# An image tower with a routed expert layer: the last token tiles leave the token stage, the rings of the final sums grow from five to eight, and slots are reordered

### What does this kernel compute?

```python
# x: (32, 256, 64, 64); patches of 4x4 pixels; 8 heads; 256 channels; 8 experts
def tokenizer(x):
    reduce_feats = x.mean((3, 5))                    # one mean per patch: 32 x 256 tokens
    q = ln(reduce_feats) @ Wq.T
    kv = ln(pixels) @ Wkv.T                          # 16 pixels of each patch
    attn = softmax(einsum('bhpd,bhpnd->bhpn', q * scale, k))
    aggre = einsum('bhpn,bhpnd->bhpd', attn, v)
    return reduce_feats + aggre @ proj_w.T + proj_b
h = concatenate([cls_tok, tokenizer(x)], axis=1)     # 32 x 257 tokens
# recurrence over the 32 images
h = h + scan(lambda s, xt: tanh(xt @ W_ih.T + b + s @ W_hh.T), layernorm(h))
# experts on n = layernorm(h): top 2 of 8 by softmax(n @ router.T)
out = n
for e in range(8):
    out = out + combine[:, e] * (gelu(n @ w1[e] + b1[e]) @ w2[e] + b2[e])
return h + out
```

### Which lines change?

1. The slots end at k = 66 instead of 68. The last unit and the class tokens (tiles 63 and 64) get their layer norm, logits and stores in the first steps of the expert stage; the buffers that this needs stay allocated through both stages, and the wait for all base and row stores at the end of the token stage goes.
2. The four pieces of weight splitting (fp32 into two fp16 halves), which ran in slots 65 to 68, run in slots 63, 64 and 65.
3. The first five tile loads of the expert stage are issued in slot 66, into the memory of `xc0`.
4. The rings of the finals (`y1`, `y2`, `hb`, `fin`) have RF = 8 buffers instead of 5; the table of step numbers has 0.82 of a step per final instead of 0.75 and starts 3.5 steps after a group instead of 3.0; late stores follow five loads behind instead of three.
5. Groups of 31, 23 and 11 token tiles (38, 30 and 18 tiles, still 86 in all); the route pieces of the last group begin six steps later.
6. Within a slot the scores are split in two halves with two transposes between them, and the router work of tile k-4 sits earlier.

```diff
-SIZES = [30, 25, 10]
+SIZES = [31, 23, 11]
+XT, AHEAD = 8, 5
-    for k in range(UNITS + 5):
+    for k in range(UNITS + 3):
         slot(eng, Unit(0, k), k < UNITS, 0 < k <= UNITS, 1 < k <= UNITS + 1, 2 < k <= UNITS + 2, k > 3)
+def weights_now(k):
+    return {UNITS - 1: [0], UNITS: [1], UNITS + 1: [2, 3]}.get(k, [])
...
+        xc_kept = sb("xc0", [P, CC, PIX])
+        xt = [xc_kept[:, :, :].rearrange("p c (h i n) -> p c h i n", i=2, n=C)[:, i // 4, i % 4, :, :] for i in range(XT)]
...
+        def load_tile(sp, g, j, k):
+            src = xs_dram[g][j * WIDE:(j + 1) * WIDE, :].rearrange("(p i) c -> p i c", i=2)
+            sp.dma_start(xt[k % XT], src).then_inc(x_in[k % XT], 16)
...
+                if u.k == UNITS + 2:
+                    sp.wait_ge(s["s_ps"], UNITS)
+                    for q in range(RX):
+                        sp.wait_ge(sent[q], 32 * len(range(q, SIZES[0], RX)))
+                    for k in range(AHEAD):
+                        load_tile(sp, 0, k, k)
                 if late:
...
             over_slots(sp, slot)
-            for p in range(2):
-                sp.wait_ge(base_out[p], 16 * len(range(p, T_ALL, 2)))
-                sp.wait_ge(row_out[p], 16 * len(range(p, T_ALL, 2)))
...
-                if u.k > UNITS:
-                    weights_high(act, u.k - UNITS - 1)
+                for k in weights_now(u.k):
+                    weights_high(act, k)
...
                 if mid:
-                    score(pe, v)
+                    score(pe, v, 0)
                 if back:
                     turn_z(pe, w, 0)
                     turn_z(pe, w, 1)
+                if mid:
+                    score(pe, v, 1)
+                if back:
+                    turn_z(pe, w, 2)
                 if front:
                     turn_rn(pe, u)
                 if back:
-                    turn_z(pe, w, 2)
+                    turn_z(pe, w, 3)
                 if mid:
                     fold_patches(pe, v)
-                if back:
-                    turn_z(pe, w, 3)
...
+                if late:
+                    turn_tok(pe, u.k - 4, FB)
                 if end:
                     recur(pe, z, 0)
                     recur(pe, z, 1)
                 if back:
                     project_out(pe, w)
-                if late:
-                    turn_tok(pe, u.k - 4)
                 if end:
                     turn_h(pe, z)
-                if mid:
-                    weigh(pe, v, front, 0)
                 if late:
-                    logits(pe, u.k - 4)
+                    logits(pe, u.k - 4, FB)
...
                 if mid:
+                    weigh(pe, v, front, 0)
                     weigh(pe, v, front, 1)
...
-        XT, AHEAD, RF, RX2, YS = 8, 5, 5, 4, 5
+        RF, RX2, YS = 8, 4, 5
...
-            ready.append(max(ready[-1] + 0.75, BEFORE[group_of(t)] + TILES[group_of(t)] + 3.0))
+            ready.append(max(ready[-1] + 0.82, BEFORE[group_of(t)] + TILES[group_of(t)] + 3.5))
...
-            return k // 2 - 1 if k % 2 == 0 and 0 <= k // 2 - 1 < 8 else None
+            return k // 2 - 4 if k % 2 == 0 and 0 <= k // 2 - 4 < 8 else None
...
-            load_x(sp, 0)
-            load_x(sp, 1)
             sp.dma_start(b2_rep[:, :, :], b2.partition_broadcast(P)).then_inc(b2_in, 16)
-            for k in range(2, AHEAD):
-                load_x(sp, k)
...
+                if k in (3, 5):
+                    keep_row(sp, UNITS - 1 + (k - 3) // 2)
+                    keep_base(sp, UNITS - 1 + (k - 3) // 2)
...
             for t in LATE:
                 load_base(sp, t)
-                if t - 3 in LATE:
-                    store_out(sp, t - 3)
-            for t in LATE[-3:]:
+                if t - 5 in LATE:
+                    store_out(sp, t - 5)
+            for t in LATE[-5:]:
                 store_out(sp, t)
...
+            for t in (UNITS - 1, UNITS):
+                route_scale(pool, t)
+                route_base(pool, t)
...
+                if k == 0:
+                    turn_cls(pe, RK)
+                if k in (2, 4):
+                    turn_tok(pe, UNITS - 2 + k // 2, RK)
+                if k in (3, 5):
+                    logits(pe, UNITS - 2 + k // 2, RK)
...
+                if k in (0, 2):
+                    route_stats(dve, UNITS - 1 + k // 2)
+                if k in (1, 3):
+                    route_norm(dve, UNITS - 1 + k // 2)
+                if k == 1:
+                    cls_out(dve, RK)
```

More of the change, by code:

```diff
@@ L135, in vit_tower @@
         xp_kept = [sb(f"xp{i}", [P, G, C]) for i in range(2)]
+        xc_kept = sb("xc0", [P, CC, PIX])
+        xt = [xc_kept[:, :, :].rearrange("p c (h i n) -> p c h i n", i=2, n=C)[:, i // 4, i % 4, :, :] for i in range(XT)]
         rw_s = sb("rw_s", [P, CC, E])
+        tokT = sb("tokT", [P, CC, P])
+        tok = [sb(f"tok{i}", [P, C]) for i in range(2)]
+        ers = sb("ers", [P, 1])
+        eve = sb("eve", [P, 1])
+        emv = sb("emv", [P, 2])
+        est = sb("est", [P, 6])
+        h2 = [sb(f"h2_{i}", [P, C]) for i in range(2)]
         iota8 = sb("iota8", [P, E])
@@ L178, in vit_tower @@
         cvec = sa("cvec", [P, C])
-        xc = [sa(f"xc{i}", [P, CC, PIX]) for i in range(XC)]
+        xc = [xc_kept] + [sa(f"xc{i}", [P, CC, PIX]) for i in range(1, XC)]
         xp = xp_kept + [sa(f"xp{i}", [P, G, C]) for i in range(2, XBUF)]
@@ L215, in vit_tower @@
         hT = [sa(f"hT{i}", [P, CC, P + 1]) for i in range(2)]
-        h2 = [sa(f"h2_{i}", [P, C]) for i in range(2)]
         zero = sa("zero", [P, C])
[L218 to L223, removed]
         xrow = [sa(f"xrow{i}", [P, C]) for i in range(RX)]
@@ L286, in load_xp, with route_stats @@
                 sp.dma_start(xp[i][:, g, :], xp_in[n, :, g, :]).then_inc(xp_sem[i], 16)
+        def route_stats(dve, t):
+            dve.wait_ge(s["h2_done"], t + 1)
+            dve.bn_stats(est[:, :], h2[t % 2][:, :]).then_inc(s["e_stat"], 1)
+            dve.wait_ge(s["e_stat"], t + 1)
+            dve.memset(held[:, :], 0.0)
+            dve.bn_aggr(emv[:, :], est[:, :]).then_inc(s["e_var"], 1)
+            dve.wait_ge(s["e_var"], t + 1)
+            dve.tensor_scalar(eve[:, :], emv[:, 1:2], EPS, None, ALU.add).then_inc(s["e_ve"], 1)
@@ new lines, in route_norm, with cls_out @@
+        def route_norm(dve, t):
+            dve.wait_ge(s["e_rs"], t + 1)
+            if t >= 2:
+                dve.wait_ge(s["base_done"], t - 1)
+                dve.wait_ge(row_out[t % 2], 16 * (t // 2))
+                dve.wait_ge(s["et_ps"], t - 1)
+            dve.tensor_scalar(tok[t % 2][:, :], h2[t % 2][:, :], emv[:, 0:1], ers[:, 0:1], ALU.subtract,
+                              ALU.mult).then_inc(s["tok_done"], 1)
+        def cls_out(dve, bank):
+            dve.wait_ge(s["cls_turned"], 1)
+            dve.wait_ge(base_out[0], 16 * UNITS // 2)
+            dve.tensor_tensor(h2[0][0:B, :], bank[0:B, 0:C], cls_row[:, :], ALU.add).then_inc(s["h2_done"], 1)
@@ new lines, in route_scale, with route_base, turn_tok @@
+        def route_scale(pool, t):
+            pool.wait_ge(s["e_ve"], t + 1)
+            pool.tensor_tensor(ers[:, :], eve[:, :], half_neg[:, 0:1], ALU.pow).then_inc(s["e_rs"], 1)
+        def route_base(pool, t):
+            pool.wait_ge(s["tok_done"], t + 1)
+            pool.tensor_tensor(h2[t % 2][:, :], h2[t % 2][:, :], tok[t % 2][:, :], ALU.add).then_inc(s["base_done"], 1)
+        def turn_tok(pe, t, bank):
+            pe.wait_ge(s["tok_done"], t + 1)
+            if t == UNITS - 1:
+                pe.wait_ge(s["h2_done"], T_ALL)
+            if t >= UNITS - 1:
+                pe.wait_ge(s["lg_done"], t)
+            if t + 4 < UNITS:
+                pe.wait_ge(s["qT_done"], 2 * (t + 5))
+            for c in range(CC):
+                last = pe.transpose(bank[:, c * P:(c + 1) * P], tok[t % 2][:, c * P:(c + 1) * P], ident[:, :])
+            last.then_inc(s["et_ps"], 1)
@@ new lines, in logits, with turn_cls @@
+        def logits(pe, t, bank):
+            pe.wait_ge(s["tokT_done"], t + 1)
+            for c in range(CC):
+                last = pe.matmul(bank[:, 256:256 + E], tokT[:, c, :], rw_s[:, c, :], start=(c == 0), stop=(c == CC - 1))
+            last.then_inc(s["lg_ps"], 1)
+        def turn_cls(pe, bank):
+            pe.wait_ge(s["clsH_done"], B)
+            pe.wait_ge(s["h2_done"], UNITS)
+            for c in range(CC):
+                last = pe.transpose(bank[0:B, c * P:(c + 1) * P], clsH[:, c, :], ident[:, :])
+            last.then_inc(s["cls_turned"], 1)
@@ new lines, in route_turned, with route_logits, keep_base @@
+        def route_turned(act, t, bank):
+            act.wait_ge(s["et_ps"], t + 1)
+            act.wait_ge(s["lg_ps"], t)
+            act.activation(tokT[:, :, :].rearrange("p c t -> p (c t)"), bank[:, 0:C], ACT.Copy).then_inc(s["tokT_done"], 1)
+        def route_logits(act, t, bank):
+            act.wait_ge(s["lg_ps"], t + 1)
```

(86 more changed lines are left out.)

### What did one profiled run look like?

How to read it: one execution, slowest core, us unless ns; L and a number is a source line. 1 busy time by engine, 2 the same in 40 slices (tenths; PEclk the granted TensorE clock), 3 DMA queues, 4 the chain that set the end, 5 groups by cost and what they waited for, 6 DMA issues and landing times. The chain is left out here.

```text
span 1705.9 us, 61722 instructions
## 1 busy us (share of the span) xinstructions
PE 1403.3 (82%) x25169; PEld 1115.7 (65%) x25169; DVE 1038.5 (61%) x2724; ACT 835.7 (49%) x1999; POOL 705.4 (41%) x854
## 2 busy tenths in 40 slices
PE   4798999899889899899888899999749896669650
PEld 3577777677777777777667777777538785448540
DVE  3566666766666667776555555678446654546443
ACT  1455556556455556555444454556346663335420
POOL 1243434334334334335545544434137734441445
PEclk9999999999999999999999999999869998889875
DMA  8968787867786877787887888774238865666666
GB/s 292 357 241 308 263 284 290 276 246 285 264 301 235 288 247 276 268 298 263 283 281 273 283 281 277 282 260 137 75 133 267 269 211 169 205 189 215 179 186 197
DMA packets 186533, 423.68 MB, mean 248 GB/s; under 512 B 23984, under 2 KB 89200, under 8 KB 186128
## 3 DMA queue, kind: packets, MB, share of 16 engines
q1 hardware_dynamic: 172160, 381.45, 64.7%
q0 software_dynamic: 14096, 38.29, 7.5%
HBM read 332.26 MB, written 87.39 MB: 246 GB/s over the span
## 5 line engine op out<-in xcount | busy, mean ns | idle before, releaser
L1039 DVE BATCH_NORM_STATS2 st<-xp 128x6 f32<-128x512 f32 x512 | 339.4, 695 | 0.4
L537 POOL TENSOR_TENSOR rs_px<-px_ve,half_neg 128x16 f32<-128x16 f32 x64 | 186.3, 2911 | 289.9 <-DVE px_ve L1044 289.9
L649 ACT ACTIVATE zT<-bank 128x512 f32<-128x512 f32 x256 | 146.1, 598 | 198.7 <-PE bank L872 198.3
L1336 POOL DMA_INDIRECT y<-ys_dram,slot x130 | 125.7, 967 | 194.8 <-DVE fin L1483 110.9
L832 PE MATMUL bank<-xc,u 128*32 128x64 f32 x8192 | 167.1, 238 | 45.7 <-issue 44.9
L832 PEld LDWEIGHTS bank<-xc,u 128*32 128x32 f32 x8192 | 151.8, 122 | 68.6 <-issue 58.3
L872 PE MATMUL bank<-ident,z_s 128*128 128x128 f32 x1024 | 159.3, 290 | 21.8 <-issue 21.0
L642 ACT ACTIVATE z_s<-bank 128x512 f32<-128x512 f32 x256 | 138.8, 597 | 62.3 <-PE bank L862 62.3
L623 ACT ACTIVATE u<-bank 128x512 f32<-128x512 f32 x256 | 132.2, 604 | 50.6 <-PE bank L812 50.6
L872 PEld LDWEIGHTS bank<-ident,z_s 128*128 128x128 f32 x1024 | 117.8, 146 | 44.0 <-issue 37.8
L310 POOL DMA_INDIRECT xs_dram<-xrow,slot x130 | 127.5, 981 | 41.7 <-issue 36.7
(11 more groups left out here) (179 smaller groups left out, 3225.8 us busy)
## 6 DMA issues: line engine op xcount, KB each, us to landing
xp<-xpix SPq DMA_DIRECT2D x256, 512.0 KB
xc<-xg SPq DMA_DIRECT2D x256, 512.0 KB
xt<-xs_dram SPq DMA_DIRECT2D x86, 256.0 KB
ys_dram<-y_s SPq DMA_DIRECT2D x86, 256.0 KB
xs_dram<-zero SPq DMA_DIRECT2D x56, 384.0 KB, 8.2
base_dram<-h SPq DMA_DIRECT2D x65, 128.0 KB, 8.0
rows_dram<-tok SPq DMA_DIRECT2D x65, 128.0 KB, 7.7
hb<-base_dram SPq DMA_DIRECT2D x65, 128.0 KB
```

What stands on the lines that cost most here:

```text
L537: pool.tensor_tensor(rs_px[:, :], px_ve[:, :], half_neg[:, :], ALU.pow).then_inc(s["px_done"], 1)
L649: act.activation(zT[:, c, :, :].rearrange("p h (a r t) -> p r h a t", r=2, t=TS)[:, r, :, :, :], BIG[f][:, :].rearrange("p (a h t) -> p h ...
L1039: dve.bn_stats(st[:, j, :], xp[u.x][:, 2 * j:2 * j + 2, :].rearrange("p i c -> p c i")).then_inc(s["st_done"], 1)
L1336: pool.indirect_dma_start(y[q][0:n, :], None, ys_dram[g], bass.IndirectOffsetOnAxis(ap=slot_u[k][0:n, t:t + 1], axis=0)).then_inc(ga_in[q] ...
```

### How long did it take before?

| | before |
|---|---|
| median of 3 runs | 1703.34 us |
| the profiled execution: its time / its span | 1707.68 / 1705.9 us |
| granted TensorE clock, mean | 0.927 |
| PE busy | 1403.3 us (82%) |
| PE weight load busy | 1115.7 us (65%) |
| DVE busy | 1038.5 us (61%) |
| ACT busy | 835.7 us (49%) |
| POOL busy | 705.4 us (41%) |
| DMA | 423.68 MB, mean 248 GB/s |

### Did it help?

Faster: a run takes 4.1% less time than it did.

The changed kernel takes 1631.3 us (median of 10 runs, 1626.78 to 1642.49); beside it the kernel before took 1703.28 us (10 runs). The ratio is 0.9587, 95% interval 0.9561 to 0.9613: 4.1% faster, some 72 us. The profiled execution has a span of 1627.1 us.

A forecast was written before the change was run, and what follows sets the result against it. It took expert tiles to be held by the finals' ring, then by DMA traffic, and the tail by GpSimd's gathers. 1703 - 55 - 20 - 5 - 10 = 1613 us; it predicted 1612, 8 times in 10 between 1580 and 1655.

The forecast's parts named there:

- The expert tiles: Expert stage behind tile 37: without blocks from the finals' five buffers, 4.1 us a tile instead of 5.3, 48 tiles saving 55 us.
- The sum of 6.6 steps: Finals in the expert stage: eight buffers at 0.82 of a step come round in 6.6 steps, so both blocks go.
- Between the stages: Earlier weight splits, deferred tiles 63 and 64 and five early loads let experts run from about 1245 us: 20 us saved.
- The tail: Late finals, bound by GpSimd's gathers at 2.5 us a final: one more final, fewer stalls, 5 us saved.
- The slot order: Token stage: reordered work fills small TensorE gaps, 10 us saved over 64 slots, the least certain term.
- The way to a slower kernel: Reordered slots or moved splitting lengthen slots by 2 us, DMA holds expert tiles at 5.3: about 1,725 us; chance of slower 0.02.

### Why was the prediction right, and where it was not?

The forecast was 1612 us, between 1580 and 1655, and almost surely faster; it came to 1631.3. The direction held for the reasons given, in the main. The gain was 72 us instead of 91, since the largest of the four terms came to half its size, and the other three to more than theirs: 28 us too little on one side and 16 us too much on the other. That these set each other off is luck and not part of the argument.

**The main cause.** The gain comes mostly from idle time taken out in four places: 27 us in the expert stage, 25 between the stages, 16 in the token stage, 10 in the tail, of a profiled span that shrank by 79 (the medians differ by 72). The largest single cause that runs show is the handling of the final sums, the finals: with five buffers and the old table of steps (0.75 of a step per final) put back in the changed kernel, it took 38 us more, and VectorE again waited 62.3 us for output stores and TensorE 54.6 us for tile loads. The old order of work in a slot put back cost 13 us, the later weight splitting and loads some 9. If these add up, 12 of the 72 us are left for the two slots fewer and the new group sizes, which no run tried alone.

**The expert tiles, forecast 55 us, measured 27.** It was argued that five buffers come round in 3.75 steps while bases are asked for four ahead and stores come three behind, that VectorE's waits and the late tile loads follow from it, and that without them a tile takes 4.1 us. The waits did go (58.1 us to none, 58.4 to 19.8), but a tile took 4.65 us, and 4.9 over all the time with finals (5.45 before); two more kernels with the same expert stage put the gain at 19 and 22 us. This step failed, the term being mis-sized: it was added up as if the DMA engines were the only limit left, and left out what the freed finals let GpSimd do. While they were held up, gathers mostly went in twos; with eight buffers up to 16 follow each other 1.25 us apart, and behind them TensorE's matmuls come one by one, 0.7 to 1.4 us apart instead of 0.11. Its waits with nothing to wait for rose from 11.9 to 32.6 us, which, counted in its waits, takes back 21 of the 39 us won at the tile loads. The new table alone does it too: with five buffers GpSimd went in runs of six and ten, and these waits were 26.9 us. A kernel that only spread the gathers over the steps brought them to 12.8 us, the way from the first to the last second product from 358 to 335 us, 50 of the forecast 55 us below that of before (385), and the kernel to 1622.63 us (ratio to the kernel before 0.950 instead of 0.959).

The trace of before had the sign. Behind its own first ten gathers, from 1403.75 us on, TensorE did ten matmuls in 8 us:

```profile
1410.00:1418.00 8.00, 2.68 (x10) 0.95 (x11) 1.56 (x3) 0.60 (x1) 4.73 (x5) 0.69 0.61 182
...
1410.87 0.27 PE L1414 MATMUL bank<-xT,xp 128*128 128x256 f16 x1 [0.99 <-issue]
1412.29 0.27 PE L1416 MATMUL bank<-xT,xp 128*128 128x256 f16 x1 [1.05 <-issue]
```

**Which part did it.** The forecast gave the gain to eight buffers together with the new table (0.82 of a step per final, 3.5 steps behind a group). In runs that split the two, the table with five buffers reached a ratio of 0.962, eight buffers with the old table 0.967, both 0.959, neither 0.981. Five buffers at 0.82 of a step come round in 4.1 steps, and that was already enough (5.6 us of store waits). The sum of 6.6 steps in the forecast was right and more than was needed.

**Between the stages, forecast 20 us, measured 25.** Deferring the last two token tiles, splitting weights earlier and loading tiles ahead let the expert stage follow 1.3 us behind the last router product of the token stage. With the splits one slot later and the loads at the stage's start this way took 7 to 11 us more and the kernel 1647.08 us (ratio 0.964); what deferring the tiles gives by itself stays open.

**The tail, forecast 5 us, measured 10.** It is bound by GpSimd, two gathers or 2.5 us a final, as forecast, and its length goes with the gathers left for it: 27 before (46.8 us) and 22 in the changed kernel (36.4 us). With five buffers and the new table 28 were left (43.3 us): the extra buffers let more gathers run ahead of the last tile. This is where they paid.

**The slot order, forecast 10 us, measured 16 in the profiles, 13 by time.** With the old order in the changed kernel the time was 1649.51 us (ratio 0.966), and TensorE's short waits for VectorE in the token stage came to 26.3 us instead of 6.8. The size is uncertain: in kernels with the same new order the last pixel-scale transpose of the token stage starts anywhere from 1182.5 to 1193.5 us, against 1199.0 before.

**The way to a slower kernel** was priced wrong. Slots longer by 2 us each are 128 us over 64 slots, which puts the kernel at about 1,800 us and not 1,725. It didn't come about: the token stage got 16 us shorter.

### What carries over to other kernels?

A ring is sized in units of the schedule around it: multiply buffers by the spacing of their uses and compare it with the distance from request to release. Where the two nearly meet (here 3.75 steps against three and the time of a store), a wider spacing in the table may do as much as more buffers. Before a ring is opened, ask what its producer does with the freedom: if that is GpSimd with indirect DMAs, pace it to the consumer, so that they don't come in long runs while TensorE works, and see what that leaves for the tail (here it gave back 12 of the 22 us gained).

### What did the runs show of the hardware?

Runs of indirect DMAs on GpSimd slow TensorE's instructions: the same gathers, spread out, brought its issue waits from 32.6 to 12.8 us. The part of the changed kernel inside the longest stop is this:

```profile
1380.00:1391.00 11.00, 3.24 (x12) 1.20 (x11) 0.00 (x0) 0.00 (x0) 6.88 (x8) 0.74 0.35 105
```

12 matmuls in 11 us, with the DMA engines 0.35 busy at 105 GB/s: not for lack of bandwidth. It began 12 us behind the first gather here, and 6 us behind it in the kernel before. VectorE and ScalarE stood still as well, for 15.4 and 12.5 us, until 1391.0 and 1391.65 us, with their inputs from TensorE ready since 1376.86 and 1378.4 us; in the kernel with the gathers spread out VectorE's longest such stop was 5.0 us. What released them the profile doesn't show. From 1300 to 1350 us GpSimd was busier (37.64 of 50 us) and the DMA share 0.86, yet TensorE did 416 matmuls; there indirect DMAs go in twos with a plain DMA between them:

```profile
1347.68 0.58 POOL L401 DMA_DIRECT2D xrow<-rows_dram  x1 [1.04 <-DMA xs_dram<-xrow,slot]
1348.56 0.98 POOL L412 DMA_INDIRECT xs_dram<-xrow,slot  x1 [0.30 <-issue]
1349.85 0.96 POOL L412 DMA_INDIRECT xs_dram<-xrow,slot  x1 [0.30 <-issue]
```

Four in a row seem to be enough, though no run tried that. In a token slot of the changed kernel with four scatters, the first at 803.99 and the last at 807.89, TensorE's 64 matmuls of the first scores break up and take until 810.4 us; in a slot without scatters, the first row, they take 1.08 us:

```profile
408.95 1.08 PE L916 MATMUL bank<-xc,u 128*32 128x64 f32 x64
...
806.76 0.33 PE L916 MATMUL bank<-xc,u 128*32 128x64 f32 x5 [0.42 <-issue]
807.48 0.32 PE L916 MATMUL bank<-xc,u 128*32 128x64 f32 x5 [0.39 <-issue]
808.23 0.33 PE L916 MATMUL bank<-xc,u 128*32 128x64 f32 x4 [0.43 <-issue]
```

Not every such stop has this cause: at 428.3 us TensorE stood for 1.79 us as "issue" in a slot without indirect DMAs.

The clock follows: from 1391 to 1395 us, after the longest stop, matmuls start 0.21 instead of 0.11 us apart and the granted clock is 0.50, the lower of its two levels (1.2 GHz). In 1500 to 1550 us, which holds the second run of 16 gathers, it is 0.82 against 1.00 without finals.

```profile
1391.00:1395.00 4.00, 3.41 (x17) 2.48 (x18) 3.61 (x7) 2.99 (x7) 0.84 (x1) 0.50 0.54 164
```

The experiment shows that the timing of the gathers matters, not by what path they hold up the engines; that stays open. The Trainium skill's page "Runtime: NRT & Kernel Launch", section "Instruction fetch mechanics", says that an engine's instructions are fetched by DMA in blocks of 16 KiB, or 256 instructions, and that the cost of crossing from one to the next is mostly hidden. The profile's instruction queue agrees with the size: 204 packets for 3.34 MB, 16.4 KB each. One packet of this queue falls into the 11 us of the stop above, while the matmuls come singly, 0.7 to 1.4 us apart, so a single late block doesn't account for it; no run here tests whether fetching has a part. The Trainium skill's page "Perfetto Trace Analysis", section "DMA Instruction — SWDGE (GPSIMD)", says that the end of such an instruction in the profile is the end of building descriptors, not of the transfer. Here the trace agrees: the last gather's instruction starts at 1621.88 us and takes 0.87 us, and by the chain of waits its data land 2.03 us after the same start.

```profile
1621.88 0.87 POOL L1363 DMA_INDIRECT y<-ys_dram,slot  x1 [0.30 <-issue]
1621.88 2.03 DMA y<-ys_dram,slot
```
